# The last 64 keys of two attention heads share one transposed block

### Which function is being tuned?

```python
h = silu(x @ W1.T + b1) @ W2.T + b2
q, k, v = split(h @ Wg.T + bg)            # 16 heads of 64
dots = einsum('bhid,bhjd->bhij', q, k) * 64 ** -0.5
dots = where(j >= i + 64, -inf, dots)     # i: query, j: key, n = 1024
out = einsum('bhij,bhjd->bhid', softmax(dots), v)
x = x + out.transpose(0, 2, 1, 3).reshape(b, n, 1024) @ Wo.T + bo
```

### What does the change do?

`fulls` counts the full blocks of 128 keys of a step, and `shared` is true for the seven steps with 64 keys over. For these, GpSimd writes the last 64 weights of both heads side by side into one tile `ends`, in two operations of their own, and TensorE transposes that tile as one block for both heads. A DMA per head copies the values of the blocks' first 64 keys in each turn into `vh`: those of head A on the upper 64 partitions, those of head B on the lower 64, with zeros beside them, and the attention product takes them in narrow matmuls of 128 queries. Scores of steps 1, 3 and 5 wait for the exp of the step before only ahead of their lower bank. The mask add covers both heads in one instruction only where the masked columns straddle the banks (step 6); otherwise there are two. `iload` now lies in `probs[1]`.

```diff
-    blocks = [-(-w // P) for w in width]
-    groups = [-(-2 * n // 4) for n in blocks]
+    fulls = [w // P for w in width]
+    shared = [w % P > 0 for w in width]
+    turns_in = [2 * n + k for n, k in zip(fulls, shared)]
+    groups = [-(-n // 4) for n in turns_in]
...
-        probs = {(c, h): sb(f"probs{c}{h}", [P, blocks[c] * P]) for c in range(STEPS) for h in range(2)}
+        probs = [sb(f"probs{c}", [P, 2, width[c]]) for c in range(STEPS)]
...
+        ends = {c: sb(f"ends{c}", [P, 2 * DH]) for c in range(STEPS) if shared[c]}
+        vh = sb("vh", [P, STEPS - 1, P])
...
-        iload = sb("iload", [P, 3 * HID], I32)
+        iload = probs[1][:].rearrange("p h n -> p (h n)").bitcast(I32)
...
+            def value_halves(n, r):
+                sp.wait_ge(v_done.sem, v_done.after("v1", n))
+                sp.wait_ge(attended.sem, attended.after(STEPS // 2 - 1, n - 1))
+                for h in range(2):
+                    sp.dma_start(vh[half(h), :, half(h)], vs[r][0:DH, 1:STEPS, half(h)]).then_inc(halves.sem, 16)
...
             with sp.Fori(0, TURNS // 2 - 1) as i:
-                load_slots(i * 2 + 2, 0)
-                load_slots(i * 2 + 3, 1)
+                for r in range(2):
+                    value_halves(i * 2 + r, r)
+                    load_slots(i * 2 + 2 + r, r)
+            for r in range(2):
+                value_halves(TURNS - 2 + r, r)
...
                 for h in range(2):
-                    here = probs[c, h][:, 0:width[c]]
-                    nc.gpsimd.tensor_scalar(here, here, recips[:, c, h:h + 1], None, ALU.mult).then_inc(normed.sem, 1)
+                    here = probs[c][:, h, 0:fulls[c] * P]
+                    last = nc.gpsimd.tensor_scalar(here, here, recips[:, c, h:h + 1], None, ALU.mult)
+                    if shared[c]:
+                        last = nc.gpsimd.tensor_scalar(ends[c][:, half(h)], probs[c][:, h, fulls[c] * P:width[c]], recips[:, c, h:h + 1], None, ALU.mult)
+                    last.then_inc(normed.sem, 1)
...
-                w = min(4, 2 * blocks[c] - 4 * g)
+                w = min(4, turns_in[c] - 4 * g)
...
-                for heads in ([slice(0, 1), slice(1, 2)] if EARLY[c] else [slice(0, 2)]):
+                for heads in ([slice(0, 2)] if lo < BANK < hi else [slice(0, 1), slice(1, 2)]):
...
                 n, s = back(i, c, 1)
-                pe.wait_ge(exped.sem, exped.after(f"{s}B", n))
+                begins = EARLY[c] and width[s] <= BANK
+                if not begins:
+                    pe.wait_ge(exped.sem, exped.after(f"{s}B", n))
...
                 for k, (b, (a, z)) in enumerate(reversed(parts)):
+                    if k == 1 and begins:
+                        pe.wait_ge(exped.sem, exped.after(f"{s}B", n))
...
-                for t in range(4 * g, min(4 * g + 4, 2 * blocks[c])):
+                for t in range(4 * g, min(4 * g + 4, turns_in[c])):
                     kb, h = t // 2, t % 2
-                    last = nc.tensor.transpose(banks[:, TRANSPOSED[g % 2], (t - 4 * g) * P:(t - 4 * g + 1) * P],
-                                               probs[c, h][:, kb * P:(kb + 1) * P], ident[:])
+                    if kb < fulls[c]:
+                        block = probs[c][:, h, kb * P:(kb + 1) * P]
+                    else:
+                        block = ends[c][:]
+                    last = nc.tensor.transpose(banks[:, TRANSPOSED[g % 2], (t - 4 * g) * P:(t - 4 * g + 1) * P], block, ident[:])
...
                 if p == 0:
                     pe.wait_ge(v_done.sem, v_done.after("v1", i))
+                    pe.wait_ge(halves.sem, halves.after("B", i))
...
-                for kb in range(blocks[c1]):
-                    q = slice(0 if kb < blocks[c0] else P, 2 * P)
+                for kb in range(fulls[c1]):
+                    q = slice(0 if kb < fulls[c0] else P, 2 * P)
                     for h in range(2):
                         last = mm(banks[half(h), ATTEND, q], vs[r][:, kb, half(h)], probst[p % 2][:, 2 * kb + h, q],
-                                  start=(kb == 0), stop=(kb == blocks[c1] - 1), skip_group_check=True)
+                                  start=(kb == 0), stop=False, skip_group_check=True)
+                for k, c in enumerate((c0, c1)):
+                    for h in range(2 if shared[c] else 0):
+                        q = slice(k * P, (k + 1) * P)
+                        last = mm(banks[half(h), ATTEND, q], vh[:, fulls[c] - 1, half(h)], probst[p % 2][:, 2 * fulls[c], q],
+                                  start=False, stop=True, skip_group_check=True)
```

More of the change, by code:

```diff
@@ L207, in macaron @@
         wo_added = T("wo_added", ["o0", "o1", "o2", "o3"])
+        halves = T("halves", HEADS, 16)
         slots = T("slots", ["h", "w", "q", "b"], 16)
         credits = {
-            "sync": [slots],
+            "sync": [slots, halves],
             "vector": [masked, maxed, inverted, taken[1], v_done, wo_added, qk_done],
@@ L299, in _ @@
             load_slots(1, 1)
+            def value_halves(n, r):
[3 more added lines that the diff above has]
+                    sp.dma_start(vh[half(h), :, half(h)], vs[r][0:DH, 1:STEPS, half(h)]).then_inc(halves.sem, 16)
+            sp.wait_ge(zeroed, 1)
             sp.wait_ge(pa.h.sem, pa.h.after("h", CHUNKS - 1))
             with sp.Fori(0, TURNS // 2 - 1) as i:
-                load_slots(i * 2 + 2, 0)
-                load_slots(i * 2 + 3, 1)
+                for r in range(2):
[3 more added lines that the diff above has]
+                value_halves(TURNS - 2 + r, r)
             out_dst = out.rearrange("(k p) d -> p k d", p=P)
@@ L353, in feed_forward @@
                 if ph is pa:
[L354 to L357, removed]
+                    nc.gpsimd.memset(vh[:], 0.0).then_inc(zeroed, 1)
                 for t in range(CHUNKS + 2):
@@ L454, in exps @@
                     src = banks[:, SCORE[h]:SCORE[h] + 2, :].rearrange("p b n -> p (b n)")[:, 0:width[c]]
-                    nc.scalar.activation(probs[c, h][:, 0:width[c]], src, ACT.Exp, bias=negmax[:, c, h:h + 1],
+                    nc.scalar.activation(probs[c][:, h, :], src, ACT.Exp, bias=negmax[:, c, h:h + 1],
                                          accum_out=sums[:, c, h:h + 1]).then_inc(exped.sem, 1)
@@ L832, in score @@
                 for k, (b, (a, z)) in enumerate(reversed(parts)):
+                    if k == 1 and begins:
+                        pe.wait_ge(exped.sem, exped.after(f"{s}B", n))
                     terms = ((0, 0), (0, 1), (1, 0))
-                    for n, (sq, sk) in enumerate(terms):
+                    for t, (sq, sk) in enumerate(terms):
                         for h in range(2):
                             last = mm(banks[:, SCORE[h] + b, 0:z - a], qt[r][sq][half(h), at_step[c] * P:(at_step[c] + 1) * P], kt[r][sk][half(h), a:z],
-                                      start=n == 0, stop=n == 2, skip_group_check=True)
-                            if n == 2 and k == len(parts) - 1:
+                                      start=t == 0, stop=t == 2, skip_group_check=True)
+                            if t == 2 and k == len(parts) - 1:
                                 last.then_inc(scored.sem, 1)
@@ L907, in _ @@
             pe.wait_ge(pa.x1.sem, pa.x1.after("x", CHUNKS - 1))
-            pe.wait_ge(zeroed, 2 * sum(width[c] < blocks[c] * P for c in range(STEPS)))
             for c in range(STEPS):
```

### What does the profiler show before the change?

One profiled execution on the slowest core, in us unless ns is written; L12 is line 12 of the kernel. 1 busy time (PEld: TensorE's weight loads), 2 busy tenths in 40 slices (PEclk: granted clock), 3 DMA queues, 4 the chain that ended last, 5 costly groups with the idle time before them and its releaser, 6 DMA issues.

```text
span 1364.8 us, 33590 instructions
## 1 busy us (share of the span) xinstructions
PE 1300.9 (95%) x10962; PEld 983.0 (72%) x10962; DVE 932.2 (68%) x2014; ACT 857.4 (63%) x1886; POOL 1040.6 (76%) x655
## 2 busy tenths in 40 slices
PE   5988999999999999999999999999999999999988
PEld 4756777777777777777777777777777777777777
DVE  5856776767767767667677676676676766767655
ACT  2446666666666666666666666666666666666642
POOL 6838787777877877777778778777787787787883
PEclk9998999999999999999999999999999999999999
DMA  4100000000000000000000000000000000000001
GB/s 115 43 0 23 23 22 21 21 21 21 0 21 21 21 21 21 21 21 21 21 21 0 21 21 21 21 21 21 21 21 21 15 6 21 21 21 0 2 14 50
DMA packets 31360, 29.46 MB, mean 22 GB/s; under 512 B 7010, under 2 KB 26339, under 8 KB 31331
## 3 DMA queue, kind: packets, MB, share of 16 engines
q1 hardware_dynamic: 31330, 29.09, 7.0%
HBM read 8.07 MB, written 2.10 MB: 7 GB/s over the span
## 4 chain that ended last, share of the span: by engine, by line
PE 75%; ACT 9%; issue 9%; DVE 4%; DMA 1%; ACTq 1%; DVEq 0%; SPq 0%; POOL 0%; POOLq 0%
PE banks L871 23%; PE banks L836 19%; PE banks L854 16%; ACT probs L455 6%; PE banks L763 4%; PE banks L767 4%; PE banks L741 3%; DVE negmax L618 2%; PE banks L733 2%; PE banks L734 2%; ACT qt L391 2%; DVE banks L613 1%; PE banks L821 1%; ACT probst L463 1%; DMA xres<-in_x 1%
## 5 line engine op out<-in xcount | busy, mean ns | idle before, releaser
L375 POOL TENSOR_SCALAR probs<-probs,recips 128x320 f32<-128x320 f32 (+7 forms) x512 | 946.6, 1866 | 261.7 <-DVE recips L623 261.7
L463 ACT ACTIVATE probst<-banks 128x512 f32<-128x512 f32 (+1 forms) x512 | 278.9, 570 | 305.0 <-PE banks L854 305.0
L455 ACT ACTIVATE probs<-banks,negmax 128x320 f32<-128x320 f32 (+7 forms) x512 | 400.3, 789 | 46.1 <-DVE negmax L618 41.7
L618 DVE TENSOR_REDUCE negmax<-banks 128x1 f32<-128x320 f32 (+7 forms) x512 | 393.7, 811 | 38.2 <-PE banks L836 12.3
L854 PE MATMUL banks<-ident,probs 128*128 128x128 f32 x2752 | 385.6, 279 | 2.1 <-DVE probst L630 1.1
L854 PEld LDWEIGHTS banks<-ident,probs 128*128 128x128 f32 x2752 | 299.5, 141 | 84.5 <-issue 77.7
L836 PE MATMUL banks<-kt,qt 64*128 64x512 f32 (+4 forms) x2496 | 303.0, 369 | 34.7 <-ACT probs L455 34.7
L871 PE MATMUL banks<-probst,vs 128*64 128x128 f32 (+1 forms) x3712 | 326.5, 327 | 0.3 <-DVE xres L648 0.3
L871 PEld LDWEIGHTS banks<-probst,vs 128*64 128x64 f32 x3712 | 231.0, 137 | 103.2 <-issue 34.8
L836 PEld LDWEIGHTS banks<-kt,qt 64*128 64x128 f32 x2496 | 193.9, 186 | 100.2 <-ACT probs L455 47.9
L630 DVE COPY probst<-banks 128x512 f32<-128x512 f32 (+1 forms) x224 | 145.4, 649 | 114.4 <-PE banks L854 114.3
(11 more groups left out here) (58 smaller groups left out, 729.5 us busy)
## 6 DMA issues: line engine op xcount, KB each, us to landing
hslot<-h_sb SPq DMA_DIRECT2D x32, 512.0 KB, 3.2
wslot<-in_wqkvt SPq DMA_DIRECT2D x32, 128.0 KB, 2.9
wslot<-wq_sb SPq DMA_DIRECT2D x32, 64.0 KB, 2.6
y<-xres SPq DMA_DIRECT2D x8, 256.0 KB, 2.3
xres<-in_x SPq DMA_DIRECT2D x2, 256.0 KB, 4.0
wo_sb<-in_wot SPq DMA_DIRECT2D x1, 512.0 KB
wq_sb<-in_wqkvt SPq DMA_DIRECT2D x1, 512.0 KB
bslot<-bqk_sb SPq DMA_DIRECT2D x32, 1.0 KB, 1.9
```

The lines of the kernel that those rows point to most:

```text
L375: nc.gpsimd.tensor_scalar(here, here, recips[:, c, h:h + 1], None, ALU.mult).then_inc(normed.sem, 1)
L455: nc.scalar.activation(probs[c, h][:, 0:width[c]], src, ACT.Exp, bias=negmax[:, c, h:h + 1], accum_out=sums[:, c, h:h + 1]).then_inc(exped ...
L463: nc.scalar.activation(probst[c // 2 % 2][:, 4 * g:4 * g + w, c % 2 * P:(c % 2 + 1) * P], banks[:, TRANSPOSED[g % 2], 0:w * P].rearrange(" ...
L618: nc.vector.tensor_reduce(negmax[:, c, h:h + 1], rows[:, h, 0:hi], AX.X, ALU.max, negate=True).then_inc(maxed.sem, 1)
```

### What were the times without the change?

| | before |
|---|---|
| time, median of 3 runs | 1366.05 us (1365.93 to 1367.63) |
| profiled execution, own time | 1366.58 us |
| its span in the profile | 1364.8 us |
| TensorE matmul busy | 1300.9 us (95%) |
| TensorE weight load busy | 983.0 us (72%) |
| VectorE busy | 932.2 us (68%) |
| ScalarE busy | 857.4 us (63%) |
| GpSimd busy | 1040.6 us (76%) |
| share of the chain that ended last | PE 75%, ACT 9%, issue 9%, DVE 4%, DMA 1% |
| granted TensorE clock, mean | 0.995 of full |
| mask adds (L613), VectorE | 384 instructions, 325 ns each |
| slot loads, issue to landing | `hslot` 3.2 us, `wslot` 2.9 and 2.6 us, `bslot` 1.9 us |

### What was expected?

TensorE's program-order work was taken to bound the kernel, with the loop of scores, mask, maximum and exp second. Per turn 0.8 - 0.1 + 0.67, about 1.35, cut to 1.2 us, times 32 is 38 us: 1328 us, range 1314 to 1346.

### Did it help?

New time over old: 0.9748, so faster.

| | before | after |
|---|---|---|
| time, median | 1367.07 us (1365.93 to 1368.75, 6 runs) | 1332.84 us (1331.41 to 1333.85, 6 runs) |
| ratio | | 0.9748, 95% interval 0.9735 to 0.9761 |
| span of the profiled execution | 1364.8 us | 1331.2 us |

What follows compares the result with a forecast made beforehand.

Steps and rivals of the forecast that it cites:

- A twin limit: TensorE in program order, and the loop of scores, mask, maximum and exp: Steady turn of 37.63 us: TensorE busy 36.74; the rest is the score loop, with waits of 0.44 and 0.23 us.
- The fewer blocks give 0.8 us per turn: TensorE's transposes: 79 blocks per turn instead of 86, at 0.14 us each, at most 0.98 us, about 0.8 left.
- The early begin hides 0.44 us ahead of step 1 and 0.23 ahead of step 3: Upper-bank scores of steps 1, 3 and 5 may start before the previous exp ends, hiding TensorE waits of 0.44 and 0.23 us.
- elsewhere: Score loop binding at other, unnamed places: a little taken off the gain, from about 1.35 to 1.2 us per turn.
- The saving of step 6 is lost in the wait for exp: Step 6: its one saved transpose block only lengthens the wait for exp ahead of step 7.
- Attention products cost 0.1 us more: Products against values: 20 wide and 46 narrow instead of 28 and 30, 10.9 us before, 11.0 after per turn.
- GpSimd's extra work is off the path: GpSimd: 14 more small operations per turn add 4.1 us to 29.6, still under the turn.
- The copy of the values is in time: The new values copy has about two steps between the last old use and the first new one.
- The strongest way to the other side: Values copy lands some 9 us after issue, not 3; TensorE stands about 2 us per turn; about 1390 us; slower: 0.05.
- The sum: Per turn: 0.8 - 0.1 + 0.67, about 1.35 us, lowered to 1.2; times 32 turns, 38 us.

### Why the prediction came close, and which steps of it missed

The kernel went from 1367.07 to 1332.84 us; 1328 was predicted, with a range of 1314 to 1346. A turn (one batch and two heads, in eight steps of 128 queries, 32 times in all) went from 37.60 to 36.56 us. The main cause of the gain is twofold and shown by taking the parts alone. Letting the scores of steps 1, 3 and 5 begin before the previous exp is done, with the mask adds split as in the change and the blocks as before, gave 16.5 us (1349.43 us as against 1365.95), and the seven saved blocks with the old order gave 13.1 us (1352.86 us). About 4 us more come only when both are there.

**A twin limit: TensorE in program order, and the loop of scores, mask, maximum and exp.** Right. TensorE stood 0.43 us ahead of step 1's scores, 0.23 ahead of step 3's and 0.22 ahead of step 7's in every turn. With the blocks alone these waits grew to 0.55, 0.33 and 0.33 us, and the saving of the steps in front of them (0, 2 and 6) vanished.

**The fewer blocks give 0.8 us per turn.** This term was mis-sized. A block was priced at busy time over count, 0.14 us. In step 5, which TensorE alone sets, the transposes take 0.93 us for eight before and 0.82 for seven after, counted to the start of what follows: 0.11 us a block. Steps 1 and 5 each saved one and got shorter by 0.10 us. So the six blocks that the prediction counted are worth 0.6 to 0.7 us and not 0.8. The Trainium skill says in Perfetto Trace Analysis, section Identifying the Most-Contended Engine, that matmul busy time is no good measure of headroom, because matmuls are pipelined, and that the busy share of the weight loads is one. The traces here agree: the two groups of transposes after the change show 392.9 us of matmul busy time, more than the 385.6 us of before, for 224 transposes fewer.

**The early begin hides 0.44 us ahead of step 1 and 0.23 ahead of step 3.** The first half was right and slightly too small: step 0 got 0.50 us shorter by the order alone. The second half was the step that failed. Step 2 got shorter by 0.29 us by the order alone, and step 3 longer by 0.30; TensorE now stood 0.24 us ahead of step 4. It had the scores of step 3 ready earlier, but VectorE adds their mask only after it has made the low half of the next turn's keys (0.74 us), and that comes without a gap behind a copy of transposed weights, a reciprocal and an output add, a row that starts when TensorE's transposes ahead of step 3 are done. The early begin moves none of these: from the scores of step 2 to the low half it is 4.67 us before and 4.68 with the order alone, and from the mask add to the scores of step 4 it is 4.07 us before and after. With the low half held to the first 64 of 512 columns, step 3 shrank from 5.76 to 5.42 us, and the kernel took 1312.58 us. The cross-check settles it. Taking the early begin away from steps 3 and 5 cost 0.04 us a turn (1335.58 us in all) with VectorE's operation at its full size, and 0.40 us a turn (1327.49 as against 1312.58 us) with the short one. The prediction had said that this loop binds "elsewhere" and took 0.15 us a turn off for it; VectorE's order of work was not followed to the place where it binds.

**The saving of step 6 is lost in the wait for exp.** Right: step 6 is 4.72 us before and 4.73 after, and the idle time ahead of step 7 grew from 0.22 to 0.33 us. Here too it is VectorE's work ahead of the mask add that sets the exp: with the low halves short, step 6 took 4.51 us and that wait was gone. Step 7 itself gained 0.04 us on the mean. It took 4.70 us in one turn and 4.80 in the next; what holds it in the second is open.

**Attention products cost 0.1 us more.** Too high, and harmless: in steps 1, 5 and 7 the time from the start of the product to the next scores is within 0.02 us of before with the blocks alone (step 5: 2.32 and 2.33 us), and in step 3 it is no longer. This error and the one in the price of a block nearly cancel: 0.8 - 0.1 = 0.7 us was forecast, and six blocks of 0.11 us are 0.66.

**GpSimd's extra work is off the path.** Right. Its busy time in a turn rose by 3.5 us, to 33.1 of 36.56, where 4.1 had been forecast; with its 448 new operations left out the turn stays at 36.56 us and the kernel took 1332.51 us.

**The copy of the values is in time.** Right: it lands 2.3 us after its issue, and the first product that needs it comes 7.1 us after the issue. The strongest way to the other side, 9 us from issue to landing, did not come about.

The sum: 0.8 - 0.1 + 0.67 less 0.15 was to be 1.2 us a turn; it was 1.04, of which step 0 alone brought 0.61. That the order's share came out near its forecast (0.52 with the deduction, 0.49 measured with the order alone) is partly luck: the deduction of 0.15 had no row behind it, and it stood in for the 0.23 us of step 3 that came back. The last turn, without next queries and keys, gained 1.76 us (36.25 to 34.49). Steps 2 and 3 together still gained 0.18 us from their two blocks (9.40 to 9.22), because one of the blocks lies in the group that VectorE's row of work starts from: the copy of it begins 0.11 us earlier and takes 0.56 us instead of 0.69, and the low half comes 4.49 us after the scores of step 2 in place of 4.67.

### What carries over to other kernels?

Where two engines are nearly level, price a change step by step from the starts of the pacing instruction, and for every wait that is to be hidden ask what the next engine in the loop has in its queue at that moment: an input that is ready earlier is worth nothing behind an operation that is still running. Saved work is won only in steps that end without a wait, so look for the change that removes the waits first; the two together gave more than their sum. A high busy share (GpSimd at 87%) and a chain of waits that runs through an engine in the last turn don't make it a limit: leaving its new work out changed nothing.

### What was unexpected in the hardware?

- The price of an fp32 transpose of 128x128 inside a stream is about 0.11 us at the full clock, by what seven take less than eight (0.82 and 0.93 us), though one shows 280 ns in the profile and busy time over count says 0.14 us.
- More work on GpSimd, 1155.0 us busy with the 448 operations on the last keys and 970.4 without, did not slow VectorE: its busy time is 924.5 us with them and 924.8 us without, and the 128x960 maximum takes 2.22 us for two in every kernel. The Trainium skill, SBUF — State Buffer, section Who interferes with whom, limits the contest between these two to VectorE's two-port modes and operations with two SBUF inputs; VectorE's large groups here read PSUM, which agrees, and no run here shows the other case.
- A copy of 64 partitions by 7 pieces of 256 bytes from SBUF to SBUF landed in 2.3 us, no later than `wslot` with 64 KB (2.5 us). The Trainium skill, DMA: Bandwidth & Descriptors, section Why small descriptors are slow (HBM only), says that such transfers inside SBUF don't pay what small pieces from HBM pay; the landing time here is in line with that, and no run here takes pieces of 256 bytes from HBM.
